# A gated-attention and MLP layer on eight cores: TensorE's waits for evicted PSUM banks merged into one wait per two or four banks

## The chip, the cores and the metric

The kernel runs on 8 cores of one Trainium2 chip, one batch entry of 4096 tokens on each core, with no exchange between cores. The metric is the device time in microseconds of the slowest core for one execution of the whole program.

## What is computed

Per core, with x of 4096 x 1024 in fp32:

```python
normed = (x - mu) * rsqrt(var + 1e-05) * norm_g + norm_b
hv = silu(normed @ W_h + b_h)                 # 1024 -> 4096
v, gate = hv[..., :2048], hv[..., 2048:]
qk = silu(normed @ W_qk + b_qk)               # 1024 -> 128
quad_q, lin_q, quad_k, lin_k = heads(qk * qk_gamma + qk_beta)
attn = relu(quad_q @ quad_k.T / 256 + rel_pos_bias) ** 2   # in groups of 256 tokens
lin_kv = lin_k.T @ v / n                      # over all tokens
out = (gate * (attn @ v + lin_q @ lin_kv)) @ W_o + b_o + x
x = layernorm(x + out)
x = layernorm(x + relu(x @ W1 + b1) @ W2 + b2)     # 1024 -> 4096 -> 1024
```

## The kernel before

The program is written engine by engine, each engine's instructions in a fixed order, with counting semaphores between them. `wge(engine, name, v)` puts a wait for counter `name` to reach `v` on the engine's next instruction. All matmuls are bf16 with fp32 sums in PSUM. PSUM is two tensors, E0 and E1, of four banks of 512 fp32 columns each. Tokens go in 32 tiles of 128.

Stage 0 loads the weights and folds the norm's scale into them.

Stage 1, over the tiles t: ScalarE normalises (`n0`, L798), TensorE transposes (`p1_T`, L563 and L569, into banks 2 and 3 of E0), ScalarE copies the result out (`nfm`, L808 and L810). `p1_qk` (L581) makes the 128 query/key channels. `p1_hv(t, s)` for s = 0 to 7 makes 512 of the 4096 channels each: a bias product (L593) and eight products (L596) into bank s % 2 of E0. ScalarE evicts each of them through Silu in `p1_hvev`, to `vt` for s < 4 (L828) and to `gt` for the rest (L835), and counts up `c_hvev`. `p1_linkT` (L605) and `p1_linkv` (L615) add the tile to the linear key-value sum, in E1. Every fourth tile up to t = 23 ScalarE also takes a square root for four later tiles, which costs it two table loads. TensorE's order in a tile is what the loop says:

```python
p1_T(t + 1); p1_hv(t, 0); p1_hv(t, 1); p1_qk(t + 1)
p1_hv(t, 2); p1_hv(t, 3); p1_linkT(t); p1_hv(t, 4)
p1_hv(t, 5); p1_linkv(t); p1_hv(t, 6); p1_hv(t, 7)
```

Results of stage 1 go to DRAM (`v_sp`, `g_sp` and others) and come back in stage 2.

Stage 2, over the steps tau: `p2_quad(tau)` (L669, L673) fills the four banks of E1; VectorE multiplies them by the gate (`gtm`, L1142, counter `c_gated`). `_emit_x2T(tau - 2)` (L767) transposes the normalised rows of an earlier tile into banks 2 and 3 of E0, and ScalarE copies them out (`xfmt`, L966, counter `c_xfmev`), then issues their transfer to DRAM. `p2_gatedT(tau - 1)` (L687) transposes `gtm` in four parts through the same two banks, copied out by ScalarE (`gfm`, L899, counter `c_gtev`); in every other step ScalarE has a Relu (L887) ahead of these copies. `p2_Wo` (L702, L705) is the output product. VectorE and ScalarE then add the input and normalise (L1152 to L1168, L907 to L913).

Stage 3, over eight blocks Ti of 512 tokens: the first product takes 32 groups ci of eight matmuls (L735), group ci into bank ci % 4 of E0; ScalarE evicts each with bias and Relu to `h1` (L941, counter `c_h1ev`). Then TensorE waits for all 32 evictions, and the second product (L747 bias, L752) goes through E1 in eight groups of 33. VectorE adds the input (L1195), both normalise, and SP stores. SP loads the next block's `xfm` after it has issued this block's stores.

Of the kernel before, what the change touches and what calls it, by code (L numbers as in the profile page):

```python
# [61 lines left out]
def build_program(NT=32, dbg=False, phases=3):  # L62
# [219 lines left out]
    def wge(eng, nm, v):  # L282
        if v > 0:
            eng.wait_ge(S[nm], v)
# [232 lines left out]
    def emit_tensor(tn):  # L517
# [68 lines left out]

        def p1_hv(t, s):
            sl2 = (t % 2) * DM
            wge(tn, "c_hvev", 8 * t + s - 1)
            if t == 0 and s == 0:  # L590
                wge(tn, "c_Tev", 2)
            pslc = E0[:, (s % 2) * 512:(s % 2) * 512 + 512]
            tn.matmul(pslc, T["ones1"][:], T["bh_eff_bf"][0:1, s * 512:(s + 1) * 512],  # L593
                      start=True, stop=False)
            for c in range(DC):
                mm = tn.matmul(pslc,  # L596
                               T["nfm"][:, sl2 + c * 128:sl2 + (c + 1) * 128],
                               T["wh"][:, c * 2 * HID + s * 512:c * 2 * HID + (s + 1) * 512],
                               start=False, stop=(c == DC - 1))
            mm.then_inc(S["c_hvmm"], 1)  # L600
# [22 lines left out]
        for t in range(NT):  # L623
            p1_T(t + 1)
            p1_hv(t, 0)
            p1_hv(t, 1)
            p1_qk(t + 1)
            p1_hv(t, 2)
            p1_hv(t, 3)
            p1_linkT(t)  # L630
            p1_hv(t, 4)
            p1_hv(t, 5)
            p1_linkv(t)
            p1_hv(t, 6)
            p1_hv(t, 7)
# [22 lines left out]
        def p2_quad(tau):  # L658
            g = tau // 2
            wge(tn, "c_attnT", g + 1)  # L660
            D["v2"].wait_upto(tn, 2 * g + 1)
            D["lq2"].wait(tn, tau)
            for b in range(4):
                wge(tn, "c_gated", 4 * (tau - 1) + b + 1)
                ps = E1[:, b * 512:(b + 1) * 512]
                for j in range(2):
                    vtile = 2 * g + j
                    a0 = (g % 2) * 512 + j * 256 + (tau % 2) * 128
                    tn.matmul(ps,  # L669
                              T["attnT"][:, a0:a0 + 128],  # L670
                              T["v2"][:, (vtile % 3) * HID + b * 512:(vtile % 3) * HID + (b + 1) * 512],
                              start=(j == 0), stop=False)
                tn.matmul(ps, T["lq2"][:, (tau % 3) * 128:(tau % 3 + 1) * 128],  # L673
                          T["linkv_bf"][:, b * 512:(b + 1) * 512],
                          start=False, stop=True).then_inc(S["c_qlin"], 1)

        def p2_gatedT(u):
            for b in range(4):
                wge(tn, "c_gated", 4 * u + b + 1)
                if b < 2:  # L680
                    wge(tn, "c_xfmev", 2 * (u - 1) + b + 1)
                else:
                    wge(tn, "c_gtev", 4 * u + b - 1)
                bank = 1024 + (b % 2) * 512
                for k in range(4):
                    ch = b * 4 + k
                    mm = tn.matmul(E0[:, bank + k * 128:bank + (k + 1) * 128],  # L687
                              T["gtm"][:, (u % 2) * HID + ch * 128:(u % 2) * HID + (ch + 1) * 128],
                              ID, start=(k == 0), stop=(k == 3), skip_group_check=True)
                mm.then_inc(S["c_gtmm"], 1)  # L690
# [20 lines left out]
        for tau in range(NT):  # L711
            p2_quad(tau)
            if tau % 2 == 0:
                p2_sim(tau // 2 + 1, tau)
            _emit_x2T(tn, tau - 2)
            p2_gatedT(tau - 1) if tau >= 1 else None
            if tau >= 1:
                p2_Wo(tau - 1, tau)
        _emit_x2T(tn, NT - 2)
        p2_gatedT(NT - 1)  # L720
        p2_Wo(NT - 1, NT)
        _emit_x2T(tn, NT - 1)

        if phases < 3:
# [4 lines left out]
        for Ti in range(NS):  # L729
            D["xfm"].wait_upto(tn, 4 * Ti + 3)  # L730
            for ci in range(32):
                wge(tn, "c_h1ev", 32 * Ti + ci - 3)
                ps = E0[:, (ci % 4) * 512:(ci % 4 + 1) * 512]
                for dc in range(DC):
                    mm = tn.matmul(ps,  # L735
                              T["w1"][:, dc * 4096 + ci * 128:dc * 4096 + (ci + 1) * 128],
                              T["xfm3"][:, (Ti % 2) * 4 * DM + dc * 512:(Ti % 2) * 4 * DM + (dc + 1) * 512],
                              start=(dc == 0), stop=(dc == DC - 1))
                mm.then_inc(S["c_w1mm"], 1)
            wge(tn, "c_h1ev", 32 * (Ti + 1))  # L740
            for tt in range(4):
                t = 4 * Ti + tt
                wge(tn, "c_pre3", t - 1)
                base = (tt % 2) * 1024
                for h in range(2):
                    ps = E1[:, base + h * 512:base + (h + 1) * 512]
                    tn.matmul(ps, T["ones1"][:], T["b2_bf"][0:1, h * 512:(h + 1) * 512],  # L747
                              start=True, stop=False)
                    for ci in range(32):
                        if Ti == 0 and tt == 0 and h == 0 and ci % 8 == 0:  # L750
                            tn.wait_ge(S["sW2"], 16 * (ci // 8 + 1))
                        mm = tn.matmul(ps,  # L752
                                  T["h1"][:, ci * 512 + tt * 128:ci * 512 + (tt + 1) * 128],
                                  T["w2"][:, ci * DM + h * 512:ci * DM + (h + 1) * 512],
                                  start=False, stop=(ci == 31))
                mm.then_inc(S["c_w2mm"], 1)

    def _emit_x2T(tn, tau):
        if tau < 0:
            return  # L760
        wge(tn, "c_x2bf", tau + 1)
        for b in range(2):
            wge(tn, "c_gtev", 4 * tau + b + 3)
            bank = 1024 + b * 512
            for k in range(4):
                c = b * 4 + k
                mm = tn.matmul(E0[:, bank + k * 128:bank + (k + 1) * 128],  # L767
                          T["x2bf"][:, (tau % 2) * DM + c * 128:(tau % 2) * DM + (c + 1) * 128],
                          T["ident"][:], start=(k == 0), stop=(k == 3), skip_group_check=True)
            mm.then_inc(S["c_x2T"], 1)  # L770
# [439 lines left out]
    with nc.Block() as block:  # L1210
        @block.vector
        def _(ve):
            emit_vector(ve)

        @block.sync
        def _(sync):
            emit_sync(sync)

        @block.gpsimd
        def _(gp):  # L1220
            emit_gpsimd(gp)

        @block.tensor
        def _(tn):
            emit_tensor(tn)

        @block.scalar
        def _(sc):
            emit_scalar(sc)
# [35 lines left out]
```

## Time and profile before

| | us |
|---|---|
| median of 2 runs | 2717.51 |
| lowest, highest | 2717.33, 2717.68 |
| the profiled execution | 2717.29 |
| its span on the slowest core (core 1) | 2715.7 |
| spans of the other cores | 2706.3 to 2715.3 |
| TensorE busy in that span | 2089.2 (77%) |
| ScalarE busy | 736.5 (27%) |
| VectorE busy | 541.5 (20%) |

PE is TensorE's matmuls, PEld its weight loads, ACT is ScalarE, DVE is VectorE, SP the engine that issues most transfers. A matmul's mark runs to the modelled end of its pipeline, so consecutive matmuls overlap in the rows: PE's pace is read from start to start. The granted clock is a share of TensorE's full clock, 1.00 for 2.4 GHz and 0.50 for 1.2 GHz. The span holds stage 1 from 157 to 866 us, stage 2 from 932 to 1622 us, and stage 3 from 1648 us to the end.

### The profile page before, as it was taken

Reading aid. Unit: us, or ns where it says so; the run is one execution under the profiler, and the core shown is the slowest. Engines: PE = TensorE matmul, PEld = TensorE weight load, DVE = VectorE, ACT = ScalarE, POOL = GpSimd, SP = SyncE. Lnnn points to the kernel's source line nnn. Section 1 sums busy time; section 2 is a strip of 40 time slices with the busy share of each in tenths; the row PEclk is TensorE's granted clock in tenths of the full one; section 3 lists DMA queues with packets and bytes.
Section 4 is the critical chain, followed back from the end, with each engine's and each line's share of the span. In section 5 each row is a group of like instructions: output and inputs, shape, how many; then the busy total and the mean of one; then the engine's idle time right before and its main releaser. Section 6 shows DMA issues by size and latency. Waiting matters only on the chain.

```text
span 2715.7 us, 28029 instructions; the slowest of 8 cores (2706.3 to 2715.7 us)
## 1 busy us (share of the span) xinstructions
PE 2089.2 (77%) x9498; PEld 887.9 (33%) x9498; DVE 541.5 (20%) x1127; ACT 736.5 (27%) x1192; POOL 70.5 (3%) x125
## 2 busy tenths in 40 slices
PE   0369988889896277777777757979797979798888
PEld 0123333333332133333333323434343434333333
DVE  0332212222111133333333320101010101020202
ACT  0044443443331022222222222131313131313131
POOL 1000000000000000000000000000000000000000
PEclk9889999999998577777787778989898989898999
DMA  9432222222124844444444418111111111111111
GB/s 142 69 129 102 101 97 99 98 98 81 76 82 106 192 133 141 134 148 142 143 133 139 137 55 155 39 39 39 39 39 39 39 39 39 39 39 39 39 39 47
DMA packets 123124, 239.50 MB, mean 88 GB/s; under 512 B 56590, under 2 KB 65095, under 8 KB 121961
## 3 DMA queue, kind: packets, MB, share of 16 engines
q1 hardware_dynamic: 80090, 129.42, 14.9%
q10 hardware_dynamic: 23040, 75.51, 8.1%
q0 software_dynamic: 19856, 32.78, 7.6%
q8 instruction: 81, 1.33, 0.2%
q14 instruction: 57, 0.47, 0.1%
HBM read 171.86 MB, written 95.42 MB: 98 GB/s over the span
## 4 chain that ended last, share of the span: by engine, by line
PE 71%; ACT 7%; DMA 7%; DVE 6%; issue 5%; another core or an unknown queue 3%; ACTq 1%; DVEq 1%; SPq 0%
PE E L596 17%; PE E L735 17%; PE E L752 17%; PE E L705 11%; DMA xfm<-xfm_sp 3%; PE E L593 3%; ACT gfm L899 2%; DVE sums L1161 1%; ACT x2bf L913 1%; PE E L702 1%; PE E L615 1%; DMA qkk<-qkk_sp 1%; PE E L687 1%; DMA xt<-x 1%
## 5 line engine op out<-in xcount | busy, mean ns | idle before, releaser
L735 PE MATMUL E<-xfm,w 128*128 128x512 bf16 x2048 | 461.2, 389 | 144.4 <-DMA xfm<-xfm_sp 144.4
L596 PE MATMUL E<-wh,nfm 128*128 128x512 bf16 x2048 | 504.9, 391 | 0.0
L752 PE MATMUL E<-w,h 128*128 128x512 bf16 x2048 | 453.2, 379 | 0.0
L735 PEld LDWEIGHTS E<-xfm,w 128*128 128x128 bf16 x2048 | 204.1, 100 | 401.2 <-issue 171.7
L705 PE MATMUL E<-wo,gfm 128*128 128x512 bf16 x1024 | 293.8, 451 | 0.0
L941 ACT ACTIVATE h<-E,b_fm 128x512 bf16<-128x512 f32 x256 | 175.9, 687 | 389.6 <-PE E L735 389.6
L752 PEld LDWEIGHTS E<-w,h 128*128 128x128 bf16 x2048 | 195.2, 98 | 241.1 <-issue 14.6
L596 PEld LDWEIGHTS E<-wh,nfm 128*128 128x128 bf16 x2048 | 183.0, 99 | 252.0 <-issue 78.5
L1195 DVE TENSOR_TENSOR pre<-E,x2r 128x1024 f32<-128x1024 f32 x32 | 39.2, 1225 | 935.2 <-PE E L752 935.2
L705 PEld LDWEIGHTS E<-wo,gfm 128*128 128x128 bf16 x1024 | 109.5, 112 | 173.9 <-issue 103.4
L835 ACT ACTIVATE gt<-E 128x512 f32<-128x512 f32 x128 | 76.5, 598 | 223.5 <-PE E L596 220.7
L948 ACT ACTIVATE sq<-pre 128x1024 bf16<-128x1024 f32 x32 | 33.8, 1057 | 368.6 <-DVE pre L1195 368.6
L907 ACT ACTIVATE sq<-pre 128x1024 bf16<-128x1024 f32 x32 | 33.8, 1057 | 358.5 <-DVE pre L1157 358.5
L828 ACT ACTIVATE vt<-E 128x512 bf16<-128x512 f32 x128 | 75.8, 597 | 201.6 <-PE E L596 201.5
L767 PE MATMUL E<-ident,x2bf 128*128 128x128 bf16 x256 | 26.3, 265 | 116.2 <-ACT x2bf L913 116.2
L593 PE MATMUL E<-bh_eff_bf,ones 1*128 1x512 bf16 x256 | 101.2, 395 | 8.0 <-ACT vt L828 8.0
L669 PE MATMUL E<-v,attnT 128*128 128x512 bf16 x256 | 77.8, 386 | 33.3 <-DMA v<-v_sp 33.3
L1112 DVE TENSOR_TENSOR linkv<-linkv,E 128x2048 f32<-128x2048 f32 x31 | 71.0, 2290 | 161.0 <-PE E L615 161.0
L687 PE MATMUL E<-ident,gtm 128*128 128x128 bf16 x512 | 66.1, 288 | 45.2 <-ACT gfm L899 28.5
L1142 DVE TENSOR_TENSOR gtm<-E,g 128x512 bf16<-128x512 f32 x128 | 79.6, 682 | 38.3 <-PE E L673 34.0
L1152 DVE SCALAR_TENSOR_TENSOR pre<-x2t,E 128x512 f32<-128x512 f32 x32 | 22.0, 688 | 294.0 <-PE E L705 294.0
L899 ACT CAST gfm<-E 128x512 bf16<-128x512 f32 x128 | 68.6, 585 | 21.9 <-PE E L687 21.6
(110 smaller groups left out, 1134.3 us busy)
## 6 DMA issues: line engine op xcount, KB each, us to landing
g_sp<-gt ACTq DMA_DIRECT2D x64, 512.0 KB, 2.8
g<-g_sp ACTq DMA_DIRECT2D x64, 512.0 KB, 5.9
xt<-x SPq DMA_DIRECT2D x32, 512.0 KB, 4.4
v_sp<-vt SPq DMA_DIRECT2D x32, 512.0 KB, 2.9
v<-v_sp SPq DMA_DIRECT2D x32, 512.0 KB, 4.6
x2t<-x SPq DMA_DIRECT2D x32, 512.0 KB, 3.3
x_sp<-x2f SPq DMA_DIRECT2D x32, 512.0 KB, 2.8
x2r<-x_sp SPq DMA_DIRECT2D x32, 512.0 KB, 4.3
```

The source lines that it names most:

```text
L593: tn.matmul(pslc, T["ones1"][:], T["bh_eff_bf"][0:1, s * 512:(s + 1) * 512], start=True, stop=False)
L596: mm = tn.matmul(pslc, T["nfm"][:, sl2 + c * 128:sl2 + (c + 1) * 128], T["wh"][:, c * 2 * HID + s * 512:c * 2 * HID + (s + 1) * 512], star ...
L669: tn.matmul(ps, T["attnT"][:, a0:a0 + 128], T["v2"][:, (vtile % 3) * HID + b * 512:(vtile % 3) * HID + (b + 1) * 512], start=(j == 0), sto ...
L687: mm = tn.matmul(E0[:, bank + k * 128:bank + (k + 1) * 128], T["gtm"][:, (u % 2) * HID + ch * 128:(u % 2) * HID + (ch + 1) * 128], ID, sta ...
L705: mm = tn.matmul(ps, T["gfm"][:, (u % 2) * HID + k * 128:(u % 2) * HID + (k + 1) * 128], T["wo"][:, k * DM + h * 512:k * DM + (h + 1) * 51 ...
L735: mm = tn.matmul(ps, T["w1"][:, dc * 4096 + ci * 128:dc * 4096 + (ci + 1) * 128], T["xfm3"][:, (Ti % 2) * 4 * DM + dc * 512:(Ti % 2) * 4 * ...
L752: mm = tn.matmul(ps, T["h1"][:, ci * 512 + tt * 128:ci * 512 + (tt + 1) * 128], T["w2"][:, ci * DM + h * 512:ci * DM + (h + 1) * 512], sta ...
L828: sc.activation(T["vt"][:, (t % 2) * HID + s * 512:(t % 2) * HID + (s + 1) * 512], src_, AF.Silu).then_inc(S["c_hvev"], 1)
L835: sc.activation(T["gt"][:, gslot + (s % 2) * 512:gslot + (s % 2) * 512 + 512], src_, AF.Silu).then_inc(S["c_hvev"], 1)
L899: sc.copy(T["gfm"][:, (u % 2) * HID + b * 512:(u % 2) * HID + (b + 1) * 512], E0[:, bank:bank + 512]).then_inc(S["c_gtev"], 1)
L941: sc.activation(T["h1"][:, ci * 512:(ci + 1) * 512], E0[:, (ci % 4) * 512:(ci % 4 + 1) * 512], AF.Relu, bias=T["b1_fm"][:, ci:ci + 1]).the ...
L1142: ve.tensor_tensor(T["gtm"][:, (tau % 2) * HID + b * 512:(tau % 2) * HID + (b + 1) * 512], E1[:, b * 512:(b + 1) * 512], T["g2"][:, gsl:gs ...
```

## The change

TensorE's waits are moved and merged; no instruction that computes or moves data is added, dropped or reordered, and no buffer changes.

- `p1_hv`: the wait on `c_hvev` stands only at even s, and asks for one eviction more: for all before s, where it asked for all but the last.
- `p2_quad`: one wait on `c_gated` for all four parts of the step before, ahead of the loop, instead of one per bank.
- `p2_gatedT`: `c_gated` for all four parts and `c_xfmev` for both copies are waited for ahead of the loop.
- first product of stage 3: the wait on `c_h1ev` stands only at every fourth ci, and asks for all evictions before ci, where it asked for all but the last three.
- `_emit_x2T`: one wait on `c_gtev` for all four copies, ahead of the loop.

```diff
@@ p1_hv
             sl2 = (t % 2) * DM
-            wge(tn, "c_hvev", 8 * t + s - 1)
+            if s % 2 == 0:
+                wge(tn, "c_hvev", 8 * t + s)
@@ p2_quad
             D["lq2"].wait(tn, tau)
+            wge(tn, "c_gated", 4 * tau)
             for b in range(4):
-                wge(tn, "c_gated", 4 * (tau - 1) + b + 1)
@@ p2_gatedT
+            wge(tn, "c_gated", 4 * u + 4)
+            wge(tn, "c_xfmev", 2 * (u - 1) + 2)
             for b in range(4):
-                wge(tn, "c_gated", 4 * u + b + 1)
-                if b < 2:
-                    wge(tn, "c_xfmev", 2 * (u - 1) + b + 1)
-                else:
+                if b >= 2:
                     wge(tn, "c_gtev", 4 * u + b - 1)
@@ first product of stage 3
             for ci in range(32):
-                wge(tn, "c_h1ev", 32 * Ti + ci - 3)
+                if ci % 4 == 0:
+                    wge(tn, "c_h1ev", 32 * Ti + ci)
@@ _emit_x2T
+        wge(tn, "c_gtev", 4 * tau + 4)
         for b in range(2):
-            wge(tn, "c_gtev", 4 * tau + b + 3)
```

The matmuls' order is the same in both; what moved is the waits on them. Line numbers shift by at most one between the two files. On TensorE in the middle of a stage 1 tile, from `p1_hv(t, 2)` to `p1_hv(t, 5)`, there stands before:

```order
L593 MATMUL E<-bh_eff_bf,ones 128x512 [waits c_hvev]
L596 MATMUL E<-wh,nfm 128x512 x8
L593 MATMUL E<-bh_eff_bf,ones 128x512 [waits c_hvev]
L596 MATMUL E<-wh,nfm 128x512 x8
L605 MATMUL E<-ident,lkfm 128x128 [waits c_heads,c_lkvadd]
L593 MATMUL E<-bh_eff_bf,ones 128x512 [waits c_hvev]
L596 MATMUL E<-wh,nfm 128x512 x8
L593 MATMUL E<-bh_eff_bf,ones 128x512 [waits c_hvev]
```

and now:

```order
L594 MATMUL E<-bh_eff_bf,ones 128x512 [waits c_hvev]
L597 MATMUL E<-wh,nfm 128x512 x8
L594 MATMUL E<-bh_eff_bf,ones 128x512
L597 MATMUL E<-wh,nfm 128x512 x8
L606 MATMUL E<-ident,lkfm 128x128 [waits c_heads,c_lkvadd]
L594 MATMUL E<-bh_eff_bf,ones 128x512 [waits c_hvev]
L597 MATMUL E<-wh,nfm 128x512 x8
L594 MATMUL E<-bh_eff_bf,ones 128x512
```

The wait left the odd s; the one at even s now asks for the eviction of the group directly ahead.

On TensorE in stage 2, where the transposes of `x2bf` are followed by those of `gtm`, before:

```order
L767 MATMUL E<-ident,x2bf 128x128 [waits c_x2bf,c_gtev]
L767 MATMUL E<-ident,x2bf 128x128 x3
L767 MATMUL E<-ident,x2bf 128x128 [waits c_gtev]
L767 MATMUL E<-ident,x2bf 128x128 x3
L687 MATMUL E<-ident,gtm 128x128 [waits c_gated,c_xfmev]
L687 MATMUL E<-ident,gtm 128x128 x3
L687 MATMUL E<-ident,gtm 128x128 [waits c_gated,c_xfmev]
L687 MATMUL E<-ident,gtm 128x128 x3
L687 MATMUL E<-ident,gtm 128x128 [waits c_gated,c_gtev]
L687 MATMUL E<-ident,gtm 128x128 x3
```

and now:

```order
L768 MATMUL E<-ident,x2bf 128x128 [waits c_x2bf,c_gtev]
L768 MATMUL E<-ident,x2bf 128x128 x7
L687 MATMUL E<-ident,gtm 128x128 [waits c_gated,c_xfmev]
L687 MATMUL E<-ident,gtm 128x128 x7
L687 MATMUL E<-ident,gtm 128x128 [waits c_gtev]
L687 MATMUL E<-ident,gtm 128x128 x3
```

The first two of the four parts of `gtm` are now one run of eight matmuls behind one wait for both copies.

On TensorE at the start of a block of stage 3, the first product, before:

```order
L735 MATMUL E<-xfm,w 128x512 [waits c_xfmev,c_x2f,sW1,xfmb,xfma]
L735 MATMUL E<-xfm,w 128x512 x31
L735 MATMUL E<-xfm,w 128x512 [waits c_h1ev]
L735 MATMUL E<-xfm,w 128x512 x7
L735 MATMUL E<-xfm,w 128x512 [waits c_h1ev]
L735 MATMUL E<-xfm,w 128x512 x7
```

and now:

```order
L736 MATMUL E<-xfm,w 128x512 [waits c_xfmev,c_x2f,sW1,xfmb,xfma]
L736 MATMUL E<-xfm,w 128x512 x31
L736 MATMUL E<-xfm,w 128x512 [waits c_h1ev]
L736 MATMUL E<-xfm,w 128x512 x31
L736 MATMUL E<-xfm,w 128x512 [waits c_h1ev]
```

Groups of four banks (32 matmuls) now follow each other behind one wait; before, each bank (8 matmuls) had its own.

## Rows read from the trace of the kernel before

**Rows 1.** The page, chain of work that ended last, by line

```profile
PE E L596 17%; PE E L735 17%; PE E L752 17%; PE E L705 11%; DMA xfm<-xfm_sp 3%; PE E L593 3%; ACT gfm L899 2%; DVE sums L1161 1%; ACT x2bf L913 1%; PE E L702 1%; PE E L615 1%; DMA qkk<-qkk_sp 1%; PE E L687 1%; DMA xt<-x 1%
```

**Rows 2.** Busy time by stage: PE, PEld, DVE, ACT, POOL busy us, clock, DMA share, GB/s

```profile
157.00:866.00 709.00, 635.27 (x2963) 252.95 (x2960) 152.59 (x258) 267.49 (x447) 53.63 (x100) 0.97 0.25 92
...
1655.00:2716.00 1061.00, 923.98 (x4143) 402.60 (x4141) 113.58 (x288) 258.00 (x383) 1.75 (x2) 0.94 0.15 44
```

**Rows 3.** Groups by line: busy us, mean ns; idle before, its releasers

```profile
L735 PE MATMUL E<-xfm,w 128*128 128x512 bf16 x2048 | 461.2, 389 | 144.4 <-DMA xfm<-xfm_sp 144.4
...
L1142 DVE TENSOR_TENSOR gtm<-E,g 128x512 bf16<-128x512 f32 x128 | 79.6, 682 | 38.3 <-PE E L673 34.0 <-DMA g<-g_sp 4.3
...
L747 PE MATMUL E<-b_bf,ones 1*128 1x512 bf16 x64 | 24.5, 382 | 8.2 <-ACT h L941 8.2
```

**Rows 4.** Timeline, stage 3, first to second product: start us, us, engine, operation

```profile
1837.70 2.97 PE L735 MATMUL E<-xfm,w 128*128 128x512 bf16 x13
...
1840.77 0.69 ACT L941 ACTIVATE h<-E,b_fm 128x512 bf16<-128x512 f32 x1 [1.04 <-PE E L735]
...
1841.71 0.37 PE L747 MATMUL E<-b_bf,ones 1*128 1x512 bf16 x1 [1.03 <-ACT h L941]
```

**Rows 5.** Timeline, stage 1, one plain tile

```profile
515.00 0.60 ACT L835 ACTIVATE gt<-E 128x512 f32<-128x512 f32 x1 [1.50 <-PE E L596]
...
515.28 0.38 PE L593 MATMUL E<-bh_eff_bf,ones 1*128 1x512 bf16 x1
...
520.70 0.60 ACT L810 CAST nfm<-E 128x512 bf16<-128x512 f32 x1
...
521.56 0.61 PE L581 MATMUL E<-nfm,wqk 128*128 128x128 bf16 x8 [1.92 <-ACT nfm L810]
...
526.46 0.39 PE L593 MATMUL E<-bh_eff_bf,ones 1*128 1x512 bf16 x1
526.57 0.60 ACT L828 ACTIVATE vt<-E 128x512 bf16<-128x512 f32 x1 [1.55 <-PE E L596]
...
530.92 0.60 ACT L835 ACTIVATE gt<-E 128x512 f32<-128x512 f32 x1 [1.50 <-PE E L596]
...
531.62 0.38 PE L593 MATMUL E<-bh_eff_bf,ones 1*128 1x512 bf16 x1
```

**Rows 6.** Timeline, stage 1, a tile with table loads

```profile
504.64 1.09 ACT L828 ACTIVATE vt<-E 128x512 bf16<-128x512 f32 x2
...
505.38 0.37 PE L593 MATMUL E<-bh_eff_bf,ones 1*128 1x512 bf16 x1 [1.78 <-ACT vt L828]
```

**Rows 7.** Busy time by tile in stage 1, L593 of s = 0 to the next

```profile
246.78:269.46 22.68, 20.77 (x96) 8.04 (x94) 4.89 (x8) 8.18 (x15) 1.61 (x3) 0.92 0.27 98
269.46:290.55 21.09, 19.18 (x96) 7.81 (x94) 4.82 (x8) 8.18 (x15) 1.61 (x3) 1.00 0.29 105
311.64:335.14 23.50, 20.81 (x95) 8.02 (x94) 6.90 (x18) 10.83 (x18) 1.61 (x3) 0.93 0.28 94
```

**Rows 8.** Timeline, stage 2, transposes and their copies in one step

```profile
1495.95 1.07 ACT L966 CAST xfmt<-E 128x512 bf16<-128x512 f32 x2 [0.72 <-PE E L767]
...
1496.68 1.07 PE L687 MATMUL E<-ident,gtm 128*128 128x128 bf16 x8 [0.60 <-ACT xfmt L966]
...
1497.63 1.07 ACT L899 CAST gfm<-E 128x512 bf16<-128x512 f32 x2 [0.61 <-PE E L687]
...
1498.36 1.07 PE L687 MATMUL E<-ident,gtm 128*128 128x128 bf16 x8 [0.61 <-ACT gfm L899]
1499.04 1.07 ACT L899 CAST gfm<-E 128x512 bf16<-128x512 f32 x2 [0.33 <-PE E L687]
```

**Rows 9.** Busy time in stage 3, second product of one row block

```profile
1977.00:2035.00 58.00, 57.72 (x261) 24.90 (x262) 10.65 (x27) 7.80 (x13) 0.00 (x0) 1.00 0.13 46
```

**Rows 10.** Timeline, stage 3, from one row block to the next

```profile
1907.44 6.95 SPq L266 DMA_DIRECT2D xfm<-xfm_sp  x4
...
1918.00 42.27 PE L735 MATMUL E<-xfm,w 128*128 128x512 bf16 x182 [17.60 <-DMA xfm<-xfm_sp]
```

## The prediction

> **What bounds the kernel now.** I read the chain that ended last first. Four TensorE lines, L596, L735, L752 and L705, hold 62% of the span in it [rows 1]: the time is set by the order of PE's own work, and a stall put into that order is paid unless a later wait of PE shrinks by as much. Next the busy time by stage: in stage 1 (157 to 866 us) PE is marked busy for 635 of 709 us at a granted clock of 0.97, in stage 3 (from 1655 us) for 924 of 1061 us at 0.94 [rows 2]. In the groups by line, the only wait of PE on an eviction in stage 3 is at L747, 8.2 us in all, and L747's waiting runs are eight, one per row block, where the program already waits for the block's last eviction [rows 3]. That wait is the yardstick for everything that the change adds. Last comes the timeline of one tile of each stage.
>
> **Stage 3 (L735).** 13 matmuls of 1 x 512 columns take 2.97 us with the last one marked 0.38, so a start follows a start by (2.97 - 0.38)/12 = 0.216 us, and this holds across the ends of groups although each group begins with a wait: a wait that is already satisfied costs nothing, so dropping three of four gives nothing back. At the handover the last L735 matmul starts at 1837.70 + 12 x 0.216 = 1840.29, its eviction starts at 1840.77 and takes 0.69, and L747 starts at 1841.71, which is 0.25 after that eviction's end [rows 4]. From start to start that is 1.42 us instead of 0.216: one full handover costs 1.20 us. After the change such a handover comes at every fourth ci but the first of a block, whose evictions L747's wait had already covered: 7 x 8 = 56 handovers, 56 x 1.20 = 67.2 us. Nothing lies beside them: the next work in PE's order is the group that waits, the four banks of E1 belong to the second product, and ScalarE has nothing else to do. Bounds: 0.15 (the cheapest exposed eviction in stage 1, below) and 1.42 a time; I take 1.20, since it is the same two instructions in the same order.
>
> The Trainium skill (TensorE: Matmul & The Clock Gate, HAM oscillation — how this bites in real kernels) reports one kernel in which double-buffering PSUM "gave no further gain". By that note this term would be 0 (rival 3); the 1.42 us handover here speaks against it.
>
> **Stage 1 (L593).** Two banks alternate; at even s PE now waits for the eviction of s-1, just behind, where it waited for that of s-2. What the stall costs is set by what PE does in between. The rule from rows 4, eviction's end + 0.25, holds here as well: the cast at 520.70 ends at 521.30 and L581 starts at 521.56 [rows 5].
> - s = 0: the eight transposes lie in between. The eviction starts at 515.00, so PE may go at 515.00 + 0.60 + 0.25 = 515.85; it went at 515.28: 0.57. For 30 tiles 17.1 us.
> - s = 2: L581 already waits 1.92 us for two casts that ScalarE does after the eviction of s = 1: nothing.
> - s = 4: one small matmul, L605. 526.57 + 0.85 - 526.46 = 0.96. For 26 tiles 25.0 us.
> - s = 4 in the six tiles where ScalarE loads a table and is late: 504.64 + 1.09 + 0.25 - 505.38 = 0.60 [rows 6]; 3.6 us.
> - s = 6: four matmuls, L615. 530.92 + 0.85 - 531.62 = 0.15. For 32 tiles 4.8 us.
> - The last tile has neither transposes nor L581 ahead: s = 0 and s = 2 there cost some 1.0 each by the 0.96: 2.0 us.
>
> Sum 52.5 us [rows 5]. Queued behind the waiting matmul is only PE's own work. ScalarE, VectorE and the queues of SP and POOL wait for PE in this stage, so all shift with it. Bounds: 0 to the full 1.20 at the 95 places of s = 0, 4 and 6 (114); I take the case-by-case sum.
>
> **The clock in stage 1.** With one window per tile, 12 of the 31 tiles behind the first show a granted clock of 0.92 or 0.93, that is a stretch at 1.2 instead of 2.4 GHz. A plain tile with such a stretch lasts 22.68 us against 21.09, +1.59; a tile with a table load lasts 23.5 with it and, in all but one case, no longer than without. So nine tiles pay for it now, the one at 246.78 among them [rows 7]. In a plain tile PE's longest idle ahead of such a stretch is the 1.92 us before L581. The change puts another 0.57 + 0.96 + 0.15 = 1.7 us of idle into every tile and moves its parts in time, so the count will move. Bounds: 0 to 26 paying tiles (all without a table load), -14 to +27 us. I take 19, a little above the middle of 9 and 26, because there is more idle in each tile and none less: 10 x 1.59 = 15.9 us. This is the softest term.
>
> **Stage 2.** L669 now waits for all four products of the step before, which were done long before, except in the second step, where the four follow each other at 0.68 us [rows 3]; between 0 and 3 x 0.68, I take 1.0. The x2 transposes wait for copies that the preceding output product has already waited for: 0. In L687, b = 0 now waits for both copies of the x2 transposes: 1495.95 + 1.07 + 0.25 = 1497.27 instead of 1496.68, +0.59. But ScalarE could not use the early bank: behind the copies it issues a transfer, and its first gfm copy starts only at 1497.63. From PE's start to ScalarE's it is 0.68 for the next pair (1498.36 to 1499.04), so that copy would now start at 1497.95 at the latest, 0.32 late [rows 8]. In every other step L887 stands ahead of it on ScalarE and hides even that. I take 0.2 for each of 15 steps, 3.0 us, since part of these transposes run at the high level; bounds 0 and 30 x 0.59 = 18. With the 1.0: 4.0 us.
>
> **Sum.** 67.2 + 52.5 + 15.9 + 4.0 = 139.6 us on the profiled execution's 2717.3 (span 2715.7, and 1.6 around it), which stands 0.2 under the median of the runs: 2857 us, 5.1% slower.
>
> **Rivals.**
> 1. No new dips: stalls as worked out, the clock in stage 1 as before: 2717.3 + 123.7 = 2841. For it: the new gaps of 0.15 to 0.96 are far shorter than the 1.92 us that is there already. Against: the longest gap stays and tiles get longer.
> 2. The clock falls in stage 3 too: if each of the 56 handovers brought a low stretch at 1.59 us, 89 us more, 2946. Against: at 1977.28 PE has just stood for such a handover and the clock stays at 1.00 for the 58 us behind it [rows 9]. The Trainium skill speaks for this one (TensorE: Matmul & The Clock Gate, A second HAM failure mode: psum-queue depth-cycling): small idle times between groups that cycle through PSUM banks can make the clock swing. No run here shows it for gaps of this length yet.
> 3. Bank rotation hides nothing in stage 3: if PE paid its handover out of something that it loses now in another way, the term would be 0 and the time 2717.3 + 139.6 - 67.2 = 2790. Against: nothing is lost now, starts follow each other at 0.216 us across the groups.
> 4. The other side, not slower: the stalls are taken out of waits that PE has anyway. PE stands 144.4 us at L735 for xfm, eight times [rows 3], more than the 67 of stage 3, and 1.92 us a tile at L581, some 60 in all, more than the 52 of stage 1. If the releasers did not move with PE, both would be swallowed and 2722 remain, within 2%. It decides at what starts the releaser. The xfm transfer is issued at 1907.44, after the last output of the block, and lands by 1918.00 [rows 10]; that output needs PE's last product, and the cast before L581 stands behind PE's own s = 1. Both move with PE, so I give this little.
>
> **Chances.** Forecast 0.62, rival 1 0.23, rival 2 0.08, rival 3 0.03, rival 4 0.04. The range 2826 to 2885 takes in the forecast and rival 1: the bottom is rival 1 less 15 for no dips at all, the top the forecast with 26 paying tiles (+11) and stage 2's upper bound in place of the 3.0 (+15), rounded up. Slower by over 2%, about what a measurement can tell here, is all but rival 4: 0.95, with 0.04 for within 2% and 0.01 for faster, should removed waits be worth more than the 0.216 us spacing shows.
>
> **What would show it.** Right: L736 idle on ScalarE's h by 56 x about 1.03 = 58 us in the groups, beside the same 144 for xfm; stage 3 about 67 us longer; L594 idle on vt and gt by some 50 us; more tiles of stage 1 with a clock under 1.00. A handover much off 1.20 us start to start, or a shorter wait for xfm, would make the sum wrong; a mean clock in stage 3 under 0.92 would be rival 2, and an unchanged count of low tiles rival 1.

## The result, and the profile after

The changed kernel takes 2835.1 us (median of 11 runs) against 2717.6 of before (10 runs). In 4 and 3 of these runs the cores of one die showed a lower granted clock and the time was up to 8% longer, whatever the kernel; every ratio here and below leaves such runs out. The ratio is 1.043, 95% interval 1.042 to 1.044, so the changed kernel is 4.3%, or 116 us, slower. Forecast were 2857, with a range of 2826 to 2885. The direction and the two large places are right, the sum is 22 us too high. The profiled execution took 2834.2 us. From the page of its slowest core, core 1, the header, TensorE's row, the granted clock in 40 slices and the chain of work that ended last:

```profile
span 2832.6 us, 27461 instructions; the slowest of 8 cores (2809.4 to 2832.6 us)
## 1 busy us (share of the span) xinstructions
PE 2122.6 (75%) x9498; PEld 891.6 (31%) x9498; DVE 541.8 (19%) x1127; ACT 737.3 (26%) x1192; POOL 70.5 (2%) x125
...
PEclk9789999999999578878777769999999999999999
...
PE 69%; ACT 10%; DMA 6%; DVE 5%; issue 5%; another core or an unknown queue 3%; DVEq 0%; ACTq 0%; SPq 0%
PE E L597 17%; PE E L736 17%; PE E L753 16%; PE E L705 10%; PE E L594 3%; DMA xfm<-xfm_sp 3%; ACT gfm L900 2%; ACT h L942 2%; PE E L687 1%; ACT x2bf L914 1%; DVE sums L1162 1%; PE E L702 1%; ACT xfmt L967 1%; PE E L616 1%
```

PE's busy time hardly moved (2089.2 before), the chain has the same four lines at its head, [rows 1], and a new entry, ScalarE's `h` at L942 with 2%: the chain now runs through the evictions of stage 3. Cores' spans and mean clocks:

```profile
core 1: 2832.6 us, clock 0.882
core 2: 2810.8 us, clock 0.888
...
core 6: 2812.1 us, clock 0.890
core 7: 2828.0 us, clock 0.883
```

The two longest cores, 1 and 7, are those with the lowest clock. The cores are 23 us apart, and were 9 us apart in the profiled execution of before. Next the groups by line (busy us, mean ns of one, idle before and what ended it):

```profile
L736 PE MATMUL E<-xfm,w 128*128 128x512 bf16 x2048 | 470.6, 389 | 194.2 <-DMA xfm<-xfm_sp 141.8 <-ACT h L942 52.4
...
L594 PE MATMUL E<-bh_eff_bf,ones 1*128 1x512 bf16 x256 | 101.9, 398 | 43.9 <-ACT vt L829 31.1 <-ACT gt L836 12.9
...
L687 PE MATMUL E<-ident,gtm 128*128 128x128 bf16 x512 | 64.6, 295 | 52.1 <-ACT xfmt L967 30.9 <-ACT gfm L900 21.1
...
L748 PE MATMUL E<-b_bf,ones 1*128 1x512 bf16 x64 | 24.5, 382 | 8.3 <-ACT h L942 8.3
```

The first row answers to L735 in [rows 3]: beside the wait for xfm, 141.8 us where it was 144.4, stand 52.4 us behind evictions. The second answers to L593, which stood idle 8.0 us: now 43.9. L748 has its 8 waits as before. Stage 2 and stage 3 by windows (PE, PEld, DVE, ACT and POOL busy us, granted clock, DMA share, GB/s), and a stretch of the first product in which several handovers lie:

```profile
980.00:1680.00 700.00, 500.69 (x2268) 222.89 (x2267) 239.46 (x510) 194.41 (x334) 0.00 (x0) 0.78 0.44 132
1704.00:2823.00 1119.00, 940.07 (x4160) 401.04 (x4160) 110.05 (x279) 256.66 (x380) 2.63 (x3) 0.94 0.15 42
1997.00:2055.00 58.00, 50.85 (x230) 22.03 (x231) 0.00 (x0) 19.37 (x29) 0.00 (x0) 1.00 0.00 1
```

The last row is the one that decides on rival 2: with a handover every 8 us the clock stays at 1.00, as in [rows 9]. It is no chance of this stretch: over the 56 handovers of each of the eight cores the clock is low only around the long waits for xfm, as before.

From the first start of L593, L669 and L735 to the last of L593, L767 and L752 (one line number later now), core 1's stages took

| | before | after | more | forecast |
|---|---|---|---|---|
| stage 1 | 700.7 | 759.7 | 59.0 | 68.4 |
| stage 2 | 689.7 | 700.3 | 10.6 | 4.0 |
| stage 3 | 1057.6 | 1118.2 | 60.6 | 67.2 |
| the three gaps around them | 267.7 | 254.4 | -13.3 | 0 |
| span | 2715.7 | 2832.6 | 116.9 | 139.6 |

The gaps hold loading: 7.3 us of the 13.3 is that stage 1 began at 150.7 instead of 158.0 us in this execution.

How a handover looks now, from the timeline of stage 3 (start us, us, engine, operation, idle before and what ended it):

```profile
1855.33 7.07 PE L736 MATMUL E<-xfm,w 128*128 128x512 bf16 x32 [0.93 <-ACT h L942]
...
1863.33 7.07 PE L736 MATMUL E<-xfm,w 128*128 128x512 bf16 x32 [0.93 <-ACT h L942]
...
1871.32 7.07 PE L736 MATMUL E<-xfm,w 128*128 128x512 bf16 x32 [0.93 <-ACT h L942]
...
1911.42 0.37 PE L748 MATMUL E<-b_bf,ones 1*128 1x512 bf16 x1 [1.04 <-ACT h L942]
```

Four groups are one run of 32 matmuls that takes 7.07 us as marked; runs start 8.00 us apart, of which 32 x 0.216 = 6.91 is work: 1.09 to 1.10 us a handover, not 1.20. The idle ahead is 0.93 here and 1.04 ahead of L748. One handover close up, and below it the two stalls of a plain tile of stage 1, at s = 4 and at s = 0:

```profile
1996.41 0.69 ACT L942 ACTIVATE h<-E,b_fm 128x512 bf16<-128x512 f32 x1 [1.04 <-PE E L736]
...
1997.24 2.10 PE L736 MATMUL E<-xfm,w 128*128 128x512 bf16 x9 [0.93 <-ACT h L942]
```

```profile
499.01 0.60 ACT L829 ACTIVATE vt<-E 128x512 bf16<-128x512 f32 x1 [1.90 <-PE E L597]
...
499.75 0.37 PE L594 MATMUL E<-bh_eff_bf,ones 1*128 1x512 bf16 x1 [0.78 <-ACT vt L829]
...
509.40 0.60 ACT L836 ACTIVATE gt<-E 128x512 f32<-128x512 f32 x1 [1.50 <-PE E L597]
...
510.14 0.37 PE L594 MATMUL E<-bh_eff_bf,ones 1*128 1x512 bf16 x1 [0.39 <-ACT gt L836]
```

The eviction at 1996.41 ends at 1997.10 and PE starts at 1997.24; 499.01 + 0.60 and 499.75; 509.40 + 0.60 and 510.14. From an eviction's end to PE's start it is 0.14 us each time, where [rows 4] and [rows 5] gave 0.25. The tiles of stage 1, by windows: a plain one without and one with a low-clock stretch, and one with table loads:

```profile
439.75:462.15 22.40, 19.31 (x93) 7.81 (x94) 4.82 (x7) 8.18 (x14) 1.61 (x3) 1.00 0.27 99
462.15:486.15 24.00, 20.90 (x94) 8.10 (x94) 4.82 (x7) 8.18 (x14) 1.61 (x3) 0.93 0.26 92
510.14:534.62 24.48, 20.90 (x94) 8.08 (x94) 7.11 (x18) 10.85 (x17) 1.60 (x3) 0.93 0.25 91
```

They answer to [rows 7]: 22.40 for 21.09, 24.00 for 22.68, 24.48 for 23.50. With one window per tile, 24 of the 31 tiles of core 1 now show a clock under 1.00, where 13 did; by core it is 15 to 26 against 11 to 13.

### The profile page after: what moved, and what is told of

Same layout as the page of the kernel before. It is cut to its first block, busy times and chain, and to the rows that moved or that the text cites. A ratio compares the mean times of both kernels' runs of the same rounds, so it can differ in the third digit from the quotient of the medians.

```text
span 2832.6 us, 27461 instructions; the slowest of 8 cores (2809.4 to 2832.6 us)
## 1 busy us (share of the span) xinstructions
PE 2122.6 (75%) x9498; PEld 891.6 (31%) x9498; DVE 541.8 (19%) x1127; ACT 737.3 (26%) x1192; POOL 70.5 (2%) x125
## 4 chain that ended last, share of the span: by engine, by line
PE 69%; ACT 10%; DMA 6%; DVE 5%; issue 5%; another core or an unknown queue 3%; DVEq 0%; ACTq 0%; SPq 0%
PE E L597 17%; PE E L736 17%; PE E L753 16%; PE E L705 10%; PE E L594 3%; DMA xfm<-xfm_sp 3%; ACT gfm L900 2%; ACT h L942 2%; PE E L687 1%; ACT x2bf L914 1%; DVE sums L1162 1%; PE E L702 1%; ACT xfmt L967 1%; PE E L616 1%
## 5 line engine op out<-in xcount | busy, mean ns | idle before, releaser
L736 PE MATMUL E<-xfm,w 128*128 128x512 bf16 x2048 | 470.6, 389 | 194.2 <-DMA xfm<-xfm_sp 141.8
L597 PE MATMUL E<-wh,nfm 128*128 128x512 bf16 x2048 | 522.4, 401 | 0.0
L942 ACT ACTIVATE h<-E,b_fm 128x512 bf16<-128x512 f32 x256 | 176.2, 688 | 448.5 <-PE E L736 448.5
L594 PE MATMUL E<-bh_eff_bf,ones 1*128 1x512 bf16 x256 | 101.9, 398 | 43.9 <-ACT vt L829 31.1
L1107 DVE CAST lktm<-E 128x128 bf16<-128x128 f32 x32 | 9.3, 292 | 349.3 <-PE E L606 349.3
```

Of the source, the lines that this page charges most:

```text
L597: mm = tn.matmul(pslc, T["nfm"][:, sl2 + c * 128:sl2 + (c + 1) * 128], T["wh"][:, c * 2 * HID + s * 512:c * 2 * HID + (s + 1) * 512], star ...
L736: mm = tn.matmul(ps, T["w1"][:, dc * 4096 + ci * 128:dc * 4096 + (ci + 1) * 128], T["xfm3"][:, (Ti % 2) * 4 * DM + dc * 512:(Ti % 2) * 4 * ...
L942: sc.activation(T["h1"][:, ci * 512:(ci + 1) * 512], E0[:, (ci % 4) * 512:(ci % 4 + 1) * 512], AF.Relu, bias=T["b1_fm"][:, ci:ci + 1]).the ...
```

## The experiments

The kernel before was run again beside each group of kernels: median 2718.7 us beside m1, m3, f1 and f2, 2726.2 beside m2, m4, m5 and p1, 2724.3 beside h1, p2, b1 and b2. Ratios are to it. For m1_stage1_only no ratio was taken: two executions stand, 2770.8 (the profiled one) and 2772.2 us, beside 2717.1 for the profiled one of before in that group and a median of 2718.7.

**The parts one by one.** Only the hunk of `p1_hv`:

```diff
-            wge(tn, "c_hvev", 8 * t + s - 1)
+            if s % 2 == 0:
+                wge(tn, "c_hvev", 8 * t + s)
```

> Only the stage 1 wait is merged (p1_hv). Theory: the parts add up, and in stage 1 two things add: the stalls themselves (1.31 us in a plain tile and 0.98 in one with table loads, as the changed kernel shows, some 38 us) and more low-clock stretches (about 10 tiles at 1.6 us). So stage 1 is 50 to 55 us longer, stages 2 and 3 as before, 2765 to 2772 us. Rival, the clock has no share: +38, about 2755. Rival, the stalls go into waits that were there: 2717.

Measured 2770.8 us in the profiled execution, 53 over before, within the expected 2765 to 2772. A plain tile without a low stretch lasts 22.40 and one with table loads 24.47, as in the changed kernel; the stalls alone are some 40 us, and the rest comes with the clock.

Only the hunks of `p2_quad`, `p2_gatedT` and `_emit_x2T`, the other two undone:

> Only the waits of stage 2 are merged (p2_quad, p2_gatedT, x2 transposes). Theory: the wait for both copies delays the first gfm copy by 0.1 to 0.3 us in every other step and the second step by about 1; with what the clock adds, 5 to 8 us, about 2724. Rival, ScalarE's transfer hides all of it: 2718. Rival, all 30 steps pay 0.5: 2733.

Measured: ratio 1.0020 (1.0008 to 1.0031), that is 5 us (2 to 8), and from the first L669 to the last x2 transpose stage 2 is 6.3 us longer, as a mean over the eight cores. The early bank is worth little: the full 0.59 us in each of 30 steps would be 18 us. That it is ScalarE's transfer which takes up the rest is read from [rows 8] and was not run apart.

Only the hunk of stage 3:

```diff
-                wge(tn, "c_h1ev", 32 * Ti + ci - 3)
+                if ci % 4 == 0:
+                    wge(tn, "c_h1ev", 32 * Ti + ci)
```

> Only the wait of the first product in stage 3 is merged. Theory: a handover costs 1.11 us from start to start (0.14 us from the eviction's end to the matmul, as in the changed kernel, not the 0.25 of L747), 56 of them, 62 us, about 2779, and the waits for xfm stay 144 us. Rival, 1.20 a handover as forecast: 2784 or more. Rival, part of it goes into the wait for xfm: under 2765.

Measured: ratio 1.0227 (1.0198 to 1.0257), 62 us (54 to 70); profiled 2787.5. The group of the first product on core 1:

```profile
L736 PE MATMUL E<-xfm,w 128*128 128x512 bf16 x2048 | 472.6, 391 | 197.1 <-DMA xfm<-xfm_sp 144.8 <-ACT h L942 52.3
```

52.3/56 = 0.93 us idle a handover, and the wait for xfm is what it was: nothing is swallowed. The parts sum to 53 + 5 + 62 = 120 us, the whole change to 116: within the 8 us either way of the third they add up.

**Where 0.25 and 0.14 come from.** L747, L581 and L702 have two waits, the one that stalls written first; the merged waits of stages 1 and 3 stand alone. So a second wait that has long been met was put behind the stalling one:

```diff
                 if ci % 4 == 0:
                     wge(tn, "c_h1ev", 32 * Ti + ci)
+                    wge(tn, "c_x2f", NT)
```

> As the stage 3 merge alone, with a second wait that has long been met put behind the one that stalls. Theory: TensorE takes each wait as an instruction of its own, and one that stands behind the stalling one adds 0.11 us: handover 1.22 instead of 1.11, idle before L736 1.04 instead of 0.94, +6 us over the stage 3 merge alone. Rival, a met wait costs nothing wherever it stands: no difference.

and, in another kernel, ahead of it:

```diff
                 if ci % 4 == 0:
+                    wge(tn, "c_x2f", NT)
                     wge(tn, "c_h1ev", 32 * Ti + ci)
```

> As the last, but with the met wait ahead of the one that stalls. Theory: it is dealt with while PE is still busy, so 1.11 and 0.94 as in the stage 3 merge alone. Rival, the number of waits counts and not their order: +6 us here too.

The same group on core 1, first with the met wait behind, then with it ahead:

```profile
L737 PE MATMUL E<-xfm,w 128*128 128x512 bf16 x2048 | 472.2, 390 | 202.1 <-DMA xfm<-xfm_sp 143.6 <-ACT h L943 58.5
```

```profile
L737 PE MATMUL E<-xfm,w 128*128 128x512 bf16 x2048 | 469.7, 389 | 197.1 <-DMA xfm<-xfm_sp 144.8 <-ACT h L943 52.3
```

58.5 against 52.3 us in 56 handovers: 0.11 us for a met wait behind the stalling one, and nothing for one ahead. The total times say less: ratios 1.0252 (1.0229 to 1.0275) and 1.0229 (1.0200 to 1.0259) overlap. By the idle ahead of the product the theory holds and the rival, that the number of waits counts, falls; cores 0 and 2 give the same (59.1 and 58.7 against 52.8 and 52.3). L747 itself bears it out. In b1_three below, the wait for the eviction is written behind the other there too:

```profile
L757 PE MATMUL E<-b_bf,ones 1*128 1x512 bf16 x64 | 24.5, 382 | 7.7 <-ACT h L951 7.4
```

That is 7.4/8 = 0.93 us a time, the idle time of the merged wait, where the kernel before has 1.04 in seven of the eight blocks. In its first block the second wait falls away, since it would ask for a count below one, and there it has 0.93 as well.

**Is it the merging or what is asked for?** The stage 3 wait merged by twos, with slack:

```diff
-                wge(tn, "c_h1ev", 32 * Ti + ci - 3)
+                if ci % 2 == 0:
+                    wge(tn, "c_h1ev", 32 * Ti + ci - 2)
```

> The kernel before with the stage 3 wait merged by twos and with slack: at every even ci PE waits for the evictions up to ci - 3, which frees the two banks that it is about to fill. Theory: not the merging costs but asking for the eviction directly ahead; here none is asked for, so starts stay 0.216 us apart over all groups, no idle before the product but for xfm, and the time is that of before, 2717. Rival, TensorE pays for a coarser wait whatever it asks for: 30 us or more slower.

Ratio 0.9993 (0.9983 to 1.0003). From its page:

```profile
L736 PE MATMUL E<-xfm,w 128*128 128x512 bf16 x2007 | 458.2, 389 | 151.0 <-DMA xfm<-xfm_sp 148.8
```

Of 151.0 us of idle 148.8 are for xfm and none is listed for an eviction. Half of the waits are gone and the time is the same: a merged wait costs only as far as it names an eviction that has not had time to finish. Here the newest eviction named is that of ci - 3, with two groups of matmuls between it and the wait; in stage 1 of the kernel before there is one, and its plain tiles have no idle ahead of L593 either.

**The clock in stage 1.** Seven matmuls whose result is never read, into a bank of E1 that is free then, in the idle time ahead of L581, first in the changed kernel, then in the kernel before. The same edit puts the stalling wait of L581 last:

```diff
-            wge(tn, "c_Tev", 2 * u + 2)
             wge(tn, "c_lkvadd", u - 1)
+            if u >= 1:
+                for c in range(7):
+                    tn.matmul(E1[:, 1536:2048], <nfm of tile u-1, c>, <wh of s = 0, c>,
+                              start=True, stop=True)
+            wge(tn, "c_Tev", 2 * u + 2)
```

> The changed kernel with seven extra matmuls (their result is never read) in the idle time of stage 1 before the query/key product, and that product's wait for its own copy put last. Theory, that idle time is what lowers the clock in stage 1: nearly all low-clock tiles go, 17 to 20 at 1.6 us, and 31 x 0.11 for the order of the waits, so about 2835 - 30 = 2805. Rival, the new stalls at s = 0 and s = 4 lower the clock as well: half of the low tiles stay, about 2820. Rival, the extra matmuls cost their own 1.5 us a tile: 2880.

> The same seven extra matmuls and the same order of waits on the kernel before. Theory: the nine tiles that pay for a low clock go, 9 x 1.6 = 14 us, and 31 x 0.11 = 3 us for the order of the waits: about 2700. Rival, the matmuls are in the way: 2717 or more.

Measured: 1.0377 (1.0355 to 1.0400) and 0.9951 (0.9934 to 0.9969), that is 103 and -13 us against before. The second is near the 17 expected; the first gains 14 us (1.0428 less 1.0377) where 30 were expected. Of either, some 3 us are the order of the waits: a plain tile without a low stretch is 0.11 us shorter in both (22.29 for 22.40, 20.98 for 21.09). Tiles of the first, on core 7: plain, with table loads, plain:

```profile
274.86:297.15 22.29, 20.82 (x101) 8.48 (x101) 4.82 (x7) 8.18 (x14) 1.61 (x3) 1.00 0.27 100
505.56:532.79 27.23, 23.74 (x101) 9.03 (x101) 7.11 (x18) 10.84 (x17) 1.61 (x3) 0.87 0.23 82
809.69:831.98 22.29, 20.82 (x100) 8.49 (x101) 3.69 (x6) 7.14 (x12) 1.72 (x4) 1.00 0.19 76
```

No plain tile behind the first, on any core, is lengthened by a low clock any more, with the stalls at s = 0 and s = 4 still in it. And in the kernel before and the changed one every low stretch of a plain tile (63 and 110 on the eight cores) begins 0.5 to 1.8 us after the idle time ahead of L581 has ended. So in plain tiles it is this idle time that lets the clock fall; the new stalls alone do not, though with them it falls more often. Why they make it fall more often was not tried.

The missing 16 us are in the tiles with table loads. As a mean over the cores the six of them last 149.6 us together in the changed kernel and 158.7 here, while the other tiles lose 25 us. What such a tile pays depends on which side of PE's wait for ScalarE at s = 4 the clock falls. The tile at 510.14 of the changed kernel and the one at 505.56 here, each cut at the start of s = 4:

```profile
510.14:524.23 14.09, 10.90 (x45) 3.99 (x46) 2.51 (x11) 8.34 (x13) 1.07 (x2) 0.88 0.11 44
524.23:534.62 10.39, 10.00 (x49) 4.09 (x49) 4.60 (x7) 2.51 (x5) 0.54 (x1) 1.00 0.44 155
```

```profile
505.56:519.64 14.08, 10.99 (x52) 4.41 (x53) 2.51 (x11) 8.33 (x13) 1.07 (x2) 0.97 0.11 44
519.64:532.79 13.15, 12.75 (x49) 4.62 (x49) 4.60 (x7) 2.51 (x5) 0.54 (x1) 0.78 0.35 123
```

In the first the low stretch lies ahead of the wait, which is 1.27 us long where it is 2.27 in a tile without such a stretch, and so takes it up; in the second it lies behind, and the tile is 2.8 us longer. Over the 48 such tiles of each of these four kernels and of m1_stage1_only this holds without exception: ahead of s = 4 nothing is paid, behind it 1.6 us for a stretch of 3.4 us and some 3 for one of 6.8. With L581's idle time filled, the wait of 2.27 us at s = 4 is the longest that is left, and the clock falls there.

**What the rivals' wait is worth.** Rival 4 rested on PE's wait for xfm. The loads were issued one row block earlier, ahead of this block's stores, first in the changed kernel, then in the kernel before:

```diff
-            wge(sync, "c_w1mm", 32 * (Ti - 1))
-            for tt in range(4):
-                ...
+            for Tn in ((0, 1) if Ti == 0 else (Ti + 1,)):
+                if Tn >= NS:
+                    continue
+                wge(sync, "c_w1mm", 32 * (Tn - 1))
+                for tt in range(4):
+                    ...
```

> The changed kernel with SP issuing the xfm loads one row block earlier, ahead of this block's stores. Theory: seven waits of 17 us of PE go (about 120 us) and PE's clock no longer falls at the start of a block (about 4 us at half speed each, 2 us lost), so about 2835 - 130 = 2705; the 56 handovers stay at 1.11 us. Rival, x2r or something else then ends the same wait: 2820. Rival, the handovers lower the clock in stage 3 once the long idle is gone: handovers with a clock of 0.9 behind them.

> The kernel before with SP issuing the xfm loads one row block earlier. Theory: the stalls that the change adds and the wait for xfm are independent, so it gains the 120 us here that it gained on the changed kernel: about 2597. Rival, part of the gain there was ScalarE's or PE's slack at the handovers: over 2610.

Measured 0.9971 (0.9931 to 1.0011) and 0.9498 (0.9481 to 0.9515): -8 us and -137 us against before. The first product in both, changed kernel first:

```profile
L739 PE MATMUL E<-xfm,w 128*128 128x512 bf16 x2048 | 461.7, 384 | 83.3 <-ACT h L945 60.3
```

```profile
L738 PE MATMUL E<-xfm,w 128*128 128x512 bf16 x2048 | 447.2, 381 | 24.5 <-DMA xfm<-xfm_sp 22.2
```

The wait for xfm falls from 144 to some 23 us, the first block's. On the changed kernel it gains 125 us against the 130 expected, with an interval of 11 us either way; on the kernel before 137 against 120, and the median of 2589.1 us is 8 under what was expected. The 137 are 122 us of wait (144.4 less 22.2) and 14 of the product itself (461.2 less 447.2 us busy), which ran at the low level for 3 to 6 us behind each long wait and no longer does. Of the 12 us between the two gains 7 show at a block's first handover, in the timeline of the changed kernel with early loads, core 2:

```profile
1956.79 1.24 ACT L958 ACTIVATE outst<-pre,nms,s_all 128x1024 f32<-128x1024 f32 x1 [0.48 <-DVE nms L1071]
...
1957.94 2.40 ACT L945 ACTIVATE h<-E,b_fm 128x512 bf16<-128x512 f32 x4
...
1960.48 1.89 PE L739 MATMUL E<-xfm,w 128*128 128x512 bf16 x8 [1.97 <-ACT h L945]
```

It idles 1.97 instead of 0.93, in six blocks, and 2.62 in one: without the long wait ScalarE is still at the normalising of the block before (L958) when the new evictions are due, and does four of them in a row from 1957.94 on. That makes the 60.3 us of the group (52.3 + 6 x 1.04 + 1.69 = 60.2). In the kernel before with early loads, whose waits have slack, one wait of 0.87 us is all that is left of it in the first product. It is the one place where the change and another wait do not simply add.

Some 5 more of the 12 us are the clock. On every core three or four of these seven longer handovers have a low stretch of 3.4 us, beginning 0.3 to 1.3 us behind them; the first product of the kernel before with early loads has none. The handover of 1.97 us at 2081.03, core 1, with the 8 us ahead and behind:

```profile
2073.00:2081.00 8.00, 6.06 (x29) 2.55 (x27) 2.94 (x9) 4.90 (x8) 0.00 (x0) 1.00 0.18 66
2081.03:2089.00 7.97, 7.97 (x30) 3.29 (x31) 0.00 (x0) 2.06 (x3) 0.00 (x0) 0.79 0.75 185
```

So what rival 2 feared does happen in stage 3 once a handover lasts this long; at 0.93 us of idle it does not.

**A version that beats both.** The early loads, the seven matmuls of stage 1 and the stalling wait written last at L581, L767, L702 and L747, on the kernel before:

```diff
@@ p2_Wo (and likewise in _emit_x2T and ahead of the second product)
-            wge(tn, "c_gtev", 4 * u + 4)
             wge(tn, "c_pre2", u)
+            wge(tn, "c_gtev", 4 * u + 4)
```

> The kernel before with three things together: the early xfm loads, the seven extra matmuls in the idle time of stage 1, and the order of two waits on PE swapped (the one that stalls put last) before the query/key product, the x2 transposes, the output product and the second product of stage 3. Theory: 120 + 12 us as run singly, and 0.11 us for each of 62 waits in stage 2 and 8 in stage 3, 7 to 8 us more: about 2717 - 140 = 2577. Rival, they do not add up: 2590 or more.

Ratio 0.9438 (0.9421 to 0.9455), median 2572.5 us: 153 us less than before, 16 or 17 less than the early loads alone, so they add up within the noise of some 5 us (12 + 8 expected). The wait in `_emit_x2T` was also merged there.

Then the same idea of filling idle places in stage 2, with matmuls on `wo` into the second bank of E0, which stage 2 does not use: 12 ahead of the wait for `x2bf`, 3 ahead of the first and 5 ahead of the third part of `gtm`'s transposes, 6 ahead of the output product:

```diff
+            for _f in range(6):
+                tn.matmul(E0[:, 512:1024], T["wo"][:, 0:128], T["wo"][:, 512:1024],
+                          start=True, stop=True)
             wge(tn, "c_gtev", 4 * u + 4)
```

> As the last, with extra matmuls (their result is never read) in the four idle places of each step of stage 2. Theory: the clock in stage 2 is low for some 300 of 690 us because of these idle places; filled, it stays high, and the output product, of which about half runs at the low level, saves 2 us or more a step: 40 to 70 us, about 2520 with a granted clock above 0.95 in stage 2. Rival, the extra matmuls delay the transposes by as much as the clock gives: 2577 or more.

Ratio 0.9211 (0.9194 to 0.9227), median 2510.2 us, 7.9% under the kernel before and 62 us under the last. Stage 2 of it by windows, and its timeline over one step on PE:

```profile
928.00:1549.00 621.00, 579.35 (x3098) 262.06 (x3096) 239.04 (x510) 194.42 (x335) 0.00 (x0) 0.99 0.48 148
```

```profile
1490.71 0.61 PE L791 MATMUL E<-ident,x2bf 128*128 128x128 bf16 x8 [0.78 <-ACT x2bf L937]
1491.15 0.81 PE L690 MATMUL E<-wo 128*128 128x512 bf16 x3
...
1495.69 0.38 PE L722 MATMUL E<-bo_bf,ones 1*128 1x512 bf16 x1
...
1496.01 3.63 PE L725 MATMUL E<-wo,gfm 128*128 128x512 bf16 x16
...
1509.67 0.61 PE L791 MATMUL E<-ident,x2bf 128*128 128x128 bf16 x8 [0.98 <-ACT x2bf L937]
```

The clock is 0.99 where it was 0.78, stage 2 takes 621 us instead of 689, and 16 matmuls of the output product take 3.63 us. In the kernel before, the first 16 of a step took 5.11 while the clock was low:

```profile
1500.88 5.11 PE L705 MATMUL E<-wo,gfm 128*128 128x512 bf16 x16
```

From one x2 transpose to the next it is 18.96 us, where it was 20.46.

## Why the prediction was right, and where its sizes were off

- **Stage 3, 67.2 forecast, 60.6 measured on core 1 and 62 alone.** Right in place, count and mechanism. The term that was mis-sized is the price of a handover. It was read at L747, which has a second wait behind the stalling one: 1.10 and not 1.20. The prediction took it because "it is the same two instructions in the same order"; the instructions are, the waits on them are not. 56 x 1.10 = 61.6.
- **Stage 1 stalls, 52.5 forecast.** The same 0.25 for 0.14 at three places a tile: of the 1.68 us expected 1.35 stay by the rule, and the plain tile grew by 22.40 - 21.09 = 1.31; at s = 6 only 0.04 us is left of 0.15. A tile with table loads grew by 0.98, and the last tile, from its first group to its last, by 1.7 (17.7 for 16.0). 25 x 1.31 + 6 x 0.98 + 1.7 = 40.3 us. With 96 places here and 56 in stage 3 at 0.11 us each, this one misread latency is 17 of the 23 us of error in the span.
- **The clock, 15.9 forecast.** 59.0 - 40.3 = 18.7 us on core 1, where low tiles went from 13 to 24. The mean over the cores is less: stage 1 grew by 51.6, so some 11 us. The step "there is more idle in each tile" was a guess at the sign and a middle of wide bounds; that it came so near is luck. The count differs by core: read tile by tile, 10 to 19 plain tiles behind the first pay, against 7 or 8 before, and stage 1 lasts 745 to 760 us by core where it lasted 700 to 701. In this execution the two longest cores are those with most such tiles (1 and 7). That the change as such drives the cores apart is not shown: in other executions of the kernel before the cores lie 11 to 31 us apart as well. "A tile with a table load lasts 23.5 with it and, in all but one case, no longer than without" is read rightly, and the exception has its reason: there the low stretch lies behind the wait at s = 4.
- **Stage 2, 4.0 forecast**, 5 measured alone (2 to 8), 10.6 in the profiled execution of the whole change. On the timeline of an odd step after, the first gfm copy stands 1508.13 - 1506.18 = 1.95 us behind the copies of x2, before 1.68: 0.27 for the 0.2 taken. The 10.6 against 5 is mostly the core: core 1's is the largest of the eight, whose mean, measured by the same starts, is 7.2, near the 6.3 of m3_stage2_only.
- **Gaps, 0 forecast, -13.3.** In the kernels with one part each stage 1 starts, as a mean over the cores, 0.1 us earlier, 3.6 earlier and 0.2 later than before, so no part brings it with it. And f1_after_fill, which has all the changed waits, has gaps of 262.7 us as a mean over the cores, where before has 265.1 and this execution 252.9. So it belongs to the execution; what in it makes stage 1 start earlier stays open.
- **Luck in the sum.** By places the forecast was too high by 6.6 (stage 3), 12.2 (stalls) and 13.3 us (gaps) and too low by 2.8 (clock) and 6.6 (stage 2): together the 22.7 of the span. Behind the 17 us of the latency stand the 13.3 of the gaps and the 9.4 the other way of clock and stage 2, and that these nearly cancel is chance.
- **Rivals.** Rival 1 falls, low tiles did rise. Rival 2 falls, 1.00 behind handovers, and comes true in part only where early loads lengthen a handover to 1.97 us of idle; so the rule of the Trainium skill (TensorE: Matmul & The Clock Gate, A second HAM failure mode: psum-queue depth-cycling) does not bite here at idle times of 0.93 us every 8 us. Rival 3 falls by the 62 us of m2_stage3_only, and with it, for this kernel, what the same page of the Trainium skill reports on double-buffering (HAM oscillation — how this bites in real kernels). Rival 4 falls by m2_stage3_only, whose wait for xfm is unchanged at 144.8 on core 1, and in stage 1 by the wait at L581, 60.4 us in all in the changed kernel and 60.5 before.

## What to carry to other kernels

A wait may be merged with its neighbours for nothing as long as it names only work that is at least one group old, and a group lasts longer than its eviction and handover (1.7 us and more against 1.3 in all cases seen here); as soon as it names the eviction directly ahead, each such wait costs the whole eviction and the hand-over to ScalarE and back, 1.1 us here. Price it by subtracting what PE does in between, and read the latency from a wait that is written the same way. Before saving waits on an engine that is the bound, look at where it waits long: the load issued a block too late was worth more (137 us) than the change cost (116), and keeping the array busy in its idle places another 13 + 62 = 75 us, of which some 3 are the order of two waits.

## What the runs showed of the hardware that was not expected

- A wait that is already met costs nothing when it stands ahead of the stalling one, and 0.11 us when it stands behind it (52.3 and 58.5 us of idle in 56 handovers; 0.93 and 1.04 us at L747 with the two orders). From an eviction's end to PE's matmul it is 0.14 us with one wait and 0.25 with a met one behind it.
- A low-clock stretch of 3.4 us costs 1.6 us where only PE's own work follows, and nothing where PE has a long enough wait for ScalarE still ahead of it in the tile (23.50 with and 23.52 without, but 25.10 with the stretch behind that wait, all before).
- The granted clock falls to the lower level around an idle time of 1.92 to 2.62 us between dense stretches, in some tiles and blocks and not in others; idle times of 0.93 us did not bring it down in stage 3, in 56 handovers on each of eight cores.
- Matmuls that compute nothing, put into idle time, shortened the kernel: 13 us in stage 1 (some 3 of them by the order of two waits) and 62 in stage 2, where the clock went from 0.78 to 0.99.
